# The last group's pair products through HBM in two halves on three queues, layer 1's output rounded straight from PSUM, and layer 2 in two other banks

## The chip, the cores and the metric

The kernel runs on one core of one Trainium2 chip (trn2). The metric is the device time of one execution in microseconds, lower is better. A profile is one execution seen by the hardware profiler; its span is the time from the first to the last instruction.

## The reference

A recommendation model's tower, all in float32, for a batch of 2048:

```
e = stack([tbl_f[ids[:, f]] for f in 26 tables], axis=1)          # (2048, 26, 128)
sd = einsum('bfd,bd->bf', e, dense)                               # 26 dot products
ss = einsum('bfd,bgd->bfg', e, e); pairs = ss[:, iu, ju]          # 325 dot products, f < g
h = concatenate([dense, sd, pairs, dense], axis=1)                # (2048, 607)
h = maximum(h @ W_top1 + b_top1, 0)                               # 512
h = maximum(h @ W_top2 + b_top2, 0)                               # 256
y = h @ W_top3                                                    # (2048, 1)
```

So each sample has 27 vectors of 128 (the dense one and 26 rows of tables), and 351 dot products of two of them.

## The kernel before

The 2048 samples go in 8 groups of 256 (`NGROUP`), each of two tiles of 128 samples. Ten of the tables have 1000 rows and are kept in SBUF; their rows are picked by one-hot matrices that VectorE makes (L701) and TensorE multiplies with the tables (`pick`, L414). The other 16 are gathered from HBM, one indirect DMA for 128 rows of one table, all issued by GpSimd one after the other (L396): 32 for each group, 256 in all. TensorE transposes the gathered rows (L433), and ScalarE and VectorE copy all 27 vectors of the samples into `ET`.

All matrices that must be exact are split into a rounded part `_hi` and a rest `_lo` (float32r), and a product is made of three: hi times hi, hi times lo, lo times hi.

**The gram products.** `gram` (L436) multiplies the 27 vectors of two samples with themselves, 8 units of 8 columns of samples for each group: units 0 to 3 are tile 0, units 4 to 7 tile 1. They alternate between the PSUM banks G0 and G1. ScalarE copies each unit into `G` in SBUF (L594). The dot products of one sample lie in a square of 27 by 27 on partitions, and layer 1 needs them as columns, with a row of `zT` for each pair. That turn is made through HBM: four DMAs write the squares (`write_squares`, L265 to L274, a block of 28 partitions each, 189 KB), and when all four have landed, 16 DMAs (`READS`, `read_pairs`, L276 to L289) read sweeps of up to 26 pairs back as rows of `zT`, in runs of 64 floats. SyncE's queue (SP) and ScalarE's issue two of the writes each. Of the reads of groups 0 to 6, SP issues 11 and ScalarE 5; of the last group (`act_reads`, L291) each issues 8.

**The tower.** When the reads have landed, ScalarE rounds `zT` to `zT_hi` (L621) and VectorE makes `zT_lo` (L731). TensorE's `layer1_dense` (L456, 12 matmuls, L465) needs only the dense features and stands behind the gram products; `layer1` (L468) has 24 matmuls with `zT_hi` (L474), then 12 with `zT_lo` (L480), into banks H0 (outputs m = 0, 1) and H1 (m = 2, 3). Then ScalarE makes relu of m = 0, 1 from PSUM into `h1T` (L628) and rounds it to `h1T_hi` (L633); VectorE makes `h1T_lo` (L737), then relu of m = 2, 3 (L743); ScalarE rounds this too, and VectorE makes its rest. `layer2` (L484) takes the first half of `h1T` (8 matmuls with hi, L496, then 4 with lo, L502), then the second half the same way. Its two outputs lie in H0 and G1. `layer3` (L507) follows, ScalarE copies the row of results and issues its store (L648, L652).

**Order.** The order of each engine's work is written out by hand in `group`. In groups 0 to 6, TensorE has a pick of the next group (16 matmuls) after layer 1 and another after layer 2, so it works while the other engines make `h1T`. The last group (7) has no next one: TensorE has nothing between `layer1_dense` and the arrival of `zT`, nor between layers 1 and 2. GpSimd has nothing to do after its last gather. `shared` is one SBUF buffer that holds `G` and later `h1T` and `h2T`. `bank_of` (L108), `USES` and `BEFORE` (L135 to L140) count the uses of each PSUM bank, from which the waits on banks are worked out.

Of the kernel before, what the change touches and what calls it, by code (L numbers as in the profile page):

```python
# [142 lines left out]
def build(nc, dense, idx, rows, gathered_tables, picked_tables, w1p, w1a, w1b, b1, w2, b2, w3,  # L143
          ident_in, vid_in, squares, y):
    with ExitStack() as ctx:
# [74 lines left out]
        z_cleared = sem("z_cleared")  # L220
        z_loaded = sem("z_loaded")
        z_hi_ready = sem("z_hi_ready")
        z_lo_ready = sem("z_lo_ready")
        x_hi_ready = sem("x_hi_ready")
        x_lo_ready = sem("x_lo_ready")

        h1_hi_ready = sem("h1_hi_ready")
        h1_lo_ready = sem("h1_lo_ready")
# [32 lines left out]
        def l1_out(m):  # L261

            return bank[bank_of(("L1", 0, m // 2))][:, (m % 2) * GROUP:(m % 2 + 1) * GROUP]

        def write_squares(eng, g, columns):  # L265
# [25 lines left out]
        def act_reads(g):  # L291

            return READS[1::2] if g + 1 == NGROUP else READS[2::3]

# [14 lines left out]
        def _(sync):  # L309
# [58 lines left out]
            for g in range(NGROUP):  # L368
                if g + 2 < NGROUP:
                    load_idx(g + 2)  # L370
                    load_dense(g + 2)
                write_squares(sync, g, (0, 1))
                read_pairs(sync, g, sync_reads(g))
# [27 lines left out]


        @block.tensor
        def _(pe):
# [63 lines left out]
            def layer1(g):  # L468

                pe.wait_ge(z_hi_ready, g + 1)  # L470
                for m in range(M1):
# [93 lines left out]
        def _(act):  # L565
# [19 lines left out]
            def copy_gram(g, units):  # L585


                for u in units:
                    b = bank_of(("G", g, u))
                    wait_full(act, "G", g, u)  # L590
                    if u == 0 and g:

                        act.wait_ge(squares_written, 16 * WRITES * g)
                    nc.scalar.activation(G[:, :, UNIT_P * u:UNIT_P * (u + 1)],  # L594
                                         bank[b][0:ROWS, 0:UNIT_P * PROWS].rearrange("m (k c) -> m c k", k=UNIT_P),
                                         ACT.Copy).then_inc(bank_empty[b], 1)

            def group(g, more):
# [11 lines left out]
                copy_gram(g, range(4, GUNITS))  # L610
                write_squares(act, g, (2, 3))
                if more:
                    copy_picked(g + 1, 0)
                    copy_picked(g + 1, 1)
                read_pairs(act, g, act_reads(g))
                if more:
                    copy_picked(g + 1, 2)
                    copy_rows(g + 1, range(NT))

                act.wait_ge(z_loaded, 16 * len(READS) * (g + 1))  # L620
                nc.scalar.activation(zT_hi[:, :, :], zT[:, :, :], ACT.Copy).then_inc(z_hi_ready, 1)  # L621
                if more:
                    copy_picked(g + 1, 3)

                b = bank_of(("L1", g, 0))
# [67 lines left out]
        def _(dve):  # L693
# [16 lines left out]
            def group(g, more):  # L710
# [8 lines left out]
                for run in DVE_RUNS:  # L719
# [9 lines left out]

                dve.wait_ge(z_hi_ready, g + 1)  # L730
                nc.vector.tensor_tensor(zT_lo[:, :, :], zT[:, :, :], zT_hi[:, :, :].bitcast(F32), op=ALU.subtract  # L731
                                        ).then_inc(z_lo_ready, 1)

                def h1_lo(u):
# [119 lines left out]
```

## Time and profile before

| | us |
|---|---|
| time, median of 3 runs | 364.74 (363.92 to 365.83) |
| the profiled execution: its own time | 363.74 |
| its span | 361.9 |
| TensorE's mean granted clock | 0.986 of full |
| busy: TensorE matmul, VectorE, ScalarE, GpSimd | 323.1, 262.3, 146.1, 247.7 |

The profiled execution took 1.84 us more than its span, and 1.0 us less than the median. TensorE's busy time is modelled, since its matmuls are pipelined. GpSimd's rows are the times in which it issues a gather, not those in which the data moves. In the rows below, PE is TensorE's matmuls, PEld its weight loads, DVE is VectorE, ACT ScalarE, POOL GpSimd, SP SyncE; a q behind an engine's name (SPq, ACTq) marks its issuing of a DMA.

### The profile page before, as it was taken

The numbers are of one execution on the slowest core, as the hardware profiler recorded it, in microseconds if no ns is written. First come the engines' busy times: TensorE is split into PE (matmuls) and PEld (weight loads), VectorE is DVE, ScalarE is ACT, GpSimd is POOL, SyncE is SP. The second block draws the span as 40 slices with busy tenths as digits, with TensorE's granted clock in tenths as the row PEclk, the third lists the DMA queues.
The fourth block names the chain that finished last, engine by engine and source line by source line (L and its number), as shares of the span: only waits on it lengthen the run. The fifth ranks groups of instructions, "written<-read, shape, count | busy, mean of one in ns | idle before, by whom it ended". The sixth has DMA issues, their size and how long they took to land.

```text
span 361.9 us, 10309 instructions
## 1 busy us (share of the span) xinstructions
PE 323.1 (89%) x4194; PEld 309.8 (86%) x4194; DVE 262.3 (72%) x745; ACT 146.1 (40%) x246; POOL 247.7 (68%) x260
## 2 busy tenths in 40 slices
PE   0776589999999999999999999999999999999255
PEld 0675479999999989999999999998999899997254
DVE  4999997978769577967698777967796868832012
ACT  2364554253525253435415452435343441536103
POOL 5777777777777777777777777777777777772000
PEclk9999999999999999999999999999999999999859
DMA  5999696573365436483459736454656345320310
GB/s 164 246 277 364 160 118 161 141 123 95 78 172 109 129 85 169 121 112 94 114 155 98 121 80 170 123 122 82 161 126 113 92 95 156 80 57 24 100 27 0
DMA packets 41559, 45.36 MB, mean 125 GB/s; under 512 B 21664, under 2 KB 34600, under 8 KB 41512
## 3 DMA queue, kind: packets, MB, share of 16 engines
q1 hardware_dynamic: 28021, 22.92, 30.7%
q0 software_dynamic: 8192, 16.79, 17.6%
q10 hardware_dynamic: 5299, 4.98, 4.7%
q8 instruction: 33, 0.54, 0.6%
q14 instruction: 14, 0.11, 0.1%
HBM read 38.47 MB, written 6.20 MB: 123 GB/s over the span
## 4 chain that ended last, share of the span: by engine, by line
POOL 63%; issue 21%; PE 9%; DMA 3%; ACT 1%; SPq 1%; DVE 1%; ACTq 0%; POOLq 0%
POOL E L396 63%; PE bank_H L474 2%; PE bank_E L414 2%; PE bank_G L451 2%; DMA squares<-shared 1%; SPq L287 1%; DMA E<-in_tbl,idx 1%; PE bank_H L480 1%; DMA idx<-in_idx 1%; DMA zT<-squares 1%; PE bank_H L496 0%; PE bank_T L433 0%; PE bank_G L496 0%; ACT h1T_hi L633 0%; PE bank_T L522 0%
## 5 line engine op out<-in xcount | busy, mean ns | idle before, releaser
L396 POOL DMA_INDIRECT E<-in_tbl,idx x256 | 247.5, 967 | 80.5 <-issue 77.9
L701 DVE TENSOR_SCALAR onehot<-rows,vid 128x256 fp32r<-128x256 int32 x640 | 200.0, 386 | 22.9 <-PE bank_E L414 18.6
L414 PE MATMUL bank_E<-onehot,table_hi 128*128 128x256 f32 x640 | 160.0, 289 | 20.9 <-DVE table_lo L783 20.9
L414 PE MATMUL bank_E<-onehot,table_lo 128*128 128x256 f32 x640 | 156.9, 284 | 0.0
L414 PEld LDWEIGHTS bank_E<-onehot,table_hi 128*128 128x128 f32 x640 | 123.6, 193 | 23.4 <-DVE table_lo L783 22.7
L414 PEld LDWEIGHTS bank_E<-onehot,table_lo 128*128 128x128 f32 x640 | 123.9, 194 | 0.0
L581 ACT ACTIVATE ET<-bank_E 128x512 f32<-128x512 f32 x40 | 32.8, 820 | 95.3 <-PE bank_E L414 92.3
L451 PEld LDWEIGHTS bank_G<-ET 128*54 128x54 f32 x2048 | 53.8, 130 | 7.3 <-issue 5.2
L451 PE MATMUL bank_G<-ET 128*54 128x54 f32 x2048 | 57.0, 214 | 1.3 <-DVE ET L708 0.9
L594 ACT ACTIVATE shared<-bank_G 119x432 f32<-119x432 f32 x64 | 34.0, 532 | 33.3 <-PE bank_G L451 28.8
L737 DVE TENSOR_TENSOR h1T_lo<-shared,h1T_hi 128x512 fp32r<-128x512 f32 x16 | 11.1, 693 | 33.4 <-ACT h1T_hi L633 33.4
L474 PE MATMUL bank_H<-zT_hi,w1p_hi 128*128 128x256 f32 (+1 forms) x96 | 24.7, 295 | 10.4 <-ACT zT_hi L621 10.4
L474 PEld LDWEIGHTS bank_H<-zT_hi,w1p_hi 128*128 128x128 f32 (+1 forms) x96 | 19.5, 203 | 10.6 <-ACT zT_hi L621 10.6
L474 PE MATMUL bank_H<-zT_hi,w1p_lo 128*128 128x256 f32 (+1 forms) x96 | 24.5, 292 | 0.0
L433 PE MATMUL bank_T<-ident,E 128*128 128x128 f32 x128 | 20.1, 280 | 0.3 <-DMA E<-in_tbl,idx 0.3
L474 PEld LDWEIGHTS bank_H<-zT_hi,w1p_lo 128*128 128x128 f32 (+1 forms) x96 | 19.5, 203 | 0.0
L572 ACT ACTIVATE ET<-bank_T 128x512 f32<-128x512 f32 (+1 forms) x32 | 18.8, 621 | 0.4
L708 DVE COPY ET<-bank_T 128x512 f32<-128x512 f32 x8 | 5.5, 692 | 18.4 <-PE bank_T L433 18.4
L731 DVE TENSOR_TENSOR zT_lo<-zT,zT_hi 128x768 fp32r<-128x768 f32 x8 | 7.7, 968 | 14.8 <-ACT zT_hi L621 14.8
L628 ACT ACTIVATE shared<-bank_H,b_sb 128x256 f32<-128x256 f32 x16 | 6.7, 471 | 24.6 <-PE bank_H L480 24.6
L666 ACT ACTIVATE table_hi<-shared 128x1024 fp32r<-128x1024 f32 x10 | 10.5, 1054 | 13.9 <-DMA shared<-in_tbl 13.9
L433 PEld LDWEIGHTS bank_T<-ident,E 128*128 128x128 f32 x128 | 14.2, 140 | 1.5 <-DMA E<-in_tbl,idx 0.6
(61 smaller groups left out, 293.8 us busy)
## 6 DMA issues: line engine op xcount, KB each, us to landing
rows<-in_rows SPq DMA_DIRECT2D x80, 128.0 KB, 5.8
shared<-in_tbl SPq DMA_DIRECT2D x10, 512.0 KB, 7.2
E<-in_tbl,idx POOLq DMA_INDIRECT x256
squares<-shared ACTq DMA_DIRECT2D x16, 189.0 KB
squares<-shared SPq DMA_DIRECT2D x16, 189.0 KB
zT<-squares SPq DMA_DIRECT2D x62, 26.0 KB
dense<-in_dense SPq DMA_DIRECT2D x8, 128.0 KB
E<-in_w1p ACTq DMA_DIRECT2D x1, 768.0 KB, 8.7
```

Source lines behind the costliest of these rows:

```text
L396: pool.indirect_dma_start(out=E[:, tile % ETILES, table, :], out_offset=None, in_=gathered_tables[table], in_offset=bass.IndirectOffsetOnA ...
L414: last = nc.tensor.matmul(bank[bank_of(("PICK", g, unit))][:, half * GROUP:(half + 1) * GROUP], part[:, k, c * D:(c + 1) * D], onehot[:, n ...
L433: last = nc.tensor.transpose(bank[b][:, k * P:(k + 1) * P], src, ident[:, :])
L451: last = nc.tensor.matmul(bank[b][r0:r0 + PROWS, k * PROWS:(k + 1) * PROWS], pair, pair, start=True, stop=True, tile_position=(0, r0))
L474: nc.tensor.matmul(l1_out(m), w[0:n, c, m * P:(m + 1) * P], zT_hi[0:n, c, :], start=False, stop=False)
L572: nc.scalar.activation(et_slots(u), t_rows(g, u), ACT.Copy).then_inc(bank_empty[bank_of(("T", g, u))], 1)
L581: nc.scalar.activation(ET[:, :, :, s:s + n], bank[b][:, 0:n * GROUP].rearrange("d (f j p) -> d p j f", f=n, j=NJ), ACT.Copy).then_inc(bank ...
L594: nc.scalar.activation(G[:, :, UNIT_P * u:UNIT_P * (u + 1)], bank[b][0:ROWS, 0:UNIT_P * PROWS].rearrange("m (k c) -> m c k", k=UNIT_P), AC ...
L666: nc.scalar.activation(table_hi[:, n, :], raw[:, n % STAGE, :], ACT.Copy).then_inc(hi_ready, 1)
L701: last = nc.vector.tensor_scalar(onehot[:, n % RING, c, :], rows_sb[n % ROWRING][:, :], vid[:, c:c + 1], None, op0=ALU.is_equal)
L731: nc.vector.tensor_tensor(zT_lo[:, :, :], zT[:, :, :], zT_hi[:, :, :].bitcast(F32), op=ALU.subtract).then_inc(z_lo_ready, 1)
L737: nc.vector.tensor_tensor(h1T_lo[:, half, :], h1T[:, half, :], h1T_hi[:, half, :].bitcast(F32), op=ALU.subtract).then_inc(h1_lo_ready, 1)
```

## The change

Three edits; two of them are in the last group alone.

1. In the last group (`LAST` = 7), the squares go to HBM as two halves, by tile. A new DRAM tensor `last_squares` and a new view `GL` of the buffer keep a tile's squares together, so each of a half's four writes has contiguous rows of 27 x 32 floats. SP issues all four writes of half 0 as soon as units 0 to 3 are copied, ScalarE all four of half 1 after units 4 to 7. Half 0 is read back by SP (12 of the 16 reads) and GpSimd (4), half 1 by SP (7), ScalarE (7) and GpSimd (2); a read now has runs of 32 floats, and there are 32 reads where there were 16. VectorE rounds half 0 of `zT`, ScalarE half 1, and VectorE makes the rests in two pieces. TensorE waits for half 0 of `zT` before `layer1_dense`, which doesn't use it.
2. In every group, ScalarE makes `h1T_hi` from PSUM in one step, with relu, and VectorE makes all of `h1T` from PSUM, outputs 2, 3 first. The new semaphore `h1_second` keeps ScalarE out of bank H1 until VectorE has read it.
3. Layer 2's two outputs lie in G0 and G1 where they lay in H0 and G1.

The diff, cut to its core:

```diff
+LAST = NGROUP - 1
+POOL_READS = (4, 2)
-    return {"G": (G0, G1) * (GUNITS // 2), "L1": (H0, H1B), "L2": (H0, G1), "L3": (T1,)}[kind][u]
+    return {"G": (G0, G1) * (GUNITS // 2), "L1": (H0, H1B), "L2": (G0, G1), "L3": (T1,)}[kind][u]
...
+        GL = shared[0:ROWS, 0:GCOLS].rearrange("q (t c p) -> q t c p", t=TILES, p=NQ)
...
+        def write_last_squares(eng, t):
+            wait_copied(eng, "G", LAST, range(t * GUNITS // TILES, (t + 1) * GUNITS // TILES))
+            for j in range(NJ):
+                h, k = divmod(j, PAIR)
+                r0 = TILE_COLS * h + SLOTS * k
+                eng.dma_start(last_squares[t, j, :, :, :], GL[r0:r0 + SQROWS, t, SLOTS * k:SLOTS * (k + 1), :]
+                              ).then_inc(half_written[t], 16)
+        def wait_last_pairs(eng, t):
+            eng.wait_ge(half_loaded[t], 16 * (len(READS) - POOL_READS[t]))
+            eng.wait_ge(half_loaded_pool[t], 16 * POOL_READS[t])
+        def read_last_pairs(eng, t, reads, loaded):
+            eng.wait_ge(half_written[t], 16 * WRITES)
+            eng.wait_ge(z_hi_ready, LAST)
+            eng.wait_ge(z_lo_ready, LAST)
+            cells = last_squares[t, :, :, :, :].rearrange("j s f q -> (s f) j q")
+            for c, row, cell, n in reads:
+                eng.dma_start(zT[row:row + n, c, :].rearrange("m (j t q) -> m j t q", j=NJ, t=TILES)[:, :, t, :],
+                              cells[cell:cell + (SLOTS + 1) * (n - 1) + 1:SLOTS + 1, :, :]
+                              ).then_inc(loaded[t], 16)
... SyncE, behind its loop over the groups
+            write_last_squares(sync, 0)
+            read_last_pairs(sync, 0, READS[POOL_READS[0]:], half_loaded)
+            read_last_pairs(sync, 1, READS[POOL_READS[1]::2], half_loaded)
... GpSimd, behind its gathers
+            for t in range(TILES):
+                read_last_pairs(pool, t, READS[:POOL_READS[t]], half_loaded_pool)
... TensorE, layer1_dense
+                if g == LAST:
+                    wait_last_pairs(pe, 0)
... TensorE, layer1, of the last group
+                    pe.wait_ge(half_z_hi_ready[0], 1)
+                    pe.wait_ge(half_z_hi_ready[1], 1)
... ScalarE, group
+                    write_last_squares(act, 1)
+                    read_last_pairs(act, 1, READS[POOL_READS[1] + 1::2], half_loaded)
+                    wait_last_pairs(act, 1)
+                    nc.scalar.activation(tile_columns(zT_hi[:, :, :], 1), tile_columns(zT[:, :, :], 1), ACT.Copy
+                                         ).then_inc(half_z_hi_ready[1], 1)
...
-                for m in (0, 1):
-                    last = nc.scalar.activation(h1T[:, m, :], l1_out(m), ACT.Relu, bias=b1_sb[:, m:m + 1])
-                last.then_inc(bank_empty[b], 1)
                 for u in (0, 1):
-                    wait_copied(act, "L1", g, [u])
-                    half = slice(2 * u, 2 * u + 2)
-                    nc.scalar.activation(h1T_hi[:, half, :], h1T[:, half, :], ACT.Copy).then_inc(h1_hi_ready, 1)
+                    if u == 1:
+                        act.wait_ge(h1_second, g + 1)
+                    for m in (2 * u, 2 * u + 1):
+                        last = nc.scalar.activation(h1T_hi[:, m, :], l1_out(m), ACT.Relu, bias=b1_sb[:, m:m + 1])
+                    last.then_inc(h1_hi_ready, 1)
... VectorE, group
+                    wait_last_pairs(dve, 0)
+                    nc.vector.tensor_copy(tile_columns(zT_hi[:, :, :], 0), tile_columns(zT[:, :, :], 0)
+                                          ).then_inc(half_z_hi_ready[0], 1)
+                    for t in range(TILES):
+                        dve.wait_ge(half_z_hi_ready[t], 1)
+                        last = nc.vector.tensor_tensor(tile_columns(zT_lo[:, :, :], t), tile_columns(zT[:, :, :], t),
+                                                       tile_columns(zT_hi[:, :, :].bitcast(F32), t), op=ALU.subtract)
+                    last.then_inc(z_lo_ready, 1)
...
-                h1_lo(0)
-                wait_full(dve, "L1", g, 1)
-                for m in (2, 3):
-                    last = nc.vector.tensor_scalar(h1T[:, m, :], l1_out(m), b1_sb[:, m:m + 1], 0.0,
-                                                   op0=ALU.add, op1=ALU.max)
-                last.then_inc(bank_empty[bank_of(("L1", g, 1))], 1)
+                wait_full(dve, "L1", g, 1)
+                h1_full(1).then_inc(h1_second, 1)
+                dve.wait_ge(h1_hi_ready, 2 * g + 1)
+                h1_full(0).then_inc(bank_empty[bank_of(("L1", g, 0))], 1)
+                wait_copied(dve, "L1", g, [0])
+                h1_lo(0)
+                dve.wait_ge(h1_second, g + 1)
+                dve.wait_ge(h1_hi_ready, 2 * g + 2)
+                dve.sem_inc(bank_empty[bank_of(("L1", g, 1))], 1)
                 h1_lo(1)
```

`h1_full(u)` is the pair of `tensor_scalar` (add the bias, maximum with 0) that L743 had for m = 2, 3, now for m = 2u, 2u + 1.

## Rows read from the trace of the kernel before

**Rows 1.** The page's chain that ended last: shares of the span by engine.
```profile
POOL 63%; issue 21%; PE 9%; DMA 3%; ACT 1%; SPq 1%; DVE 1%; ACTq 0%; POOLq 0%
```
**Rows 2.** That chain in order of time: start, duration, what; from 307 us on.
```profile
307.38 2.52 DMA E<-in_tbl,idx
...
318.41 1.92 PE bank_E L414 x16
...
336.57 5.34 DMA squares<-shared
...
344.84 1.81 DMA zT<-squares
```
**Rows 3.** Waits from 50 to 330 us: total, times, longest.
```profile
PE bank_H L433 <- DMA E<-in_tbl,idx: 1.6, 1, 1.6
```
**Rows 4.** Timeline, last group: gram copies, the issuing of writes and reads, the rounding.
```profile
330.58 0.53 ACT L594 ACTIVATE shared<-bank_G 119x432 f32<-119x432 f32 x1 [0.27 <-PE bank_G L451]
...
335.59 0.53 ACT L594 ACTIVATE shared<-bank_G 119x432 f32<-119x432 f32 x1 [0.27 <-PE bank_G L451]
336.19 0.75 SPq L273 DMA_DIRECT2D squares<-shared  x2
336.20 0.85 ACTq L273 DMA_DIRECT2D squares<-shared  x2
341.93 3.29 SPq L287 DMA_DIRECT2D zT<-squares  x8
341.93 3.09 ACTq L287 DMA_DIRECT2D zT<-squares  x8
346.67 0.84 ACT L621 ACTIVATE zT_hi<-zT 128x768 fp32r<-128x768 f32 x1 [10.54 <-DMA zT<-squares]
```
**Rows 5.** Busy time by stretch: PE, PEld, DVE, ACT, POOL, clock, DMA share, GB/s.
```profile
337.00:340.40 3.40, 0.15 (x2) 0.00 (x0) 0.00 (x0) 0.00 (x0) 0.00 (x0) 1.00 0.79 205
340.40:341.90 1.50, 0.00 (x0) 0.00 (x0) 0.00 (x0) 0.00 (x0) 0.00 (x0) 0.83 0.08 32
343.00:346.00 3.00, 0.00 (x0) 0.00 (x0) 0.00 (x0) 0.00 (x0) 0.00 (x0) 0.50 0.50 110
```
**Rows 6.** The same view (same columns): layer 1 of the last group.
```profile
347.56:351.57 4.01, 4.01 (x19) 4.01 (x19) 0.94 (x1) 0.00 (x0) 0.00 (x0) 0.50 0.00 0
351.57:353.85 2.28, 2.28 (x19) 2.11 (x18) 0.00 (x0) 0.63 (x2) 0.00 (x0) 0.99 0.00 0
```
**Rows 7.** Timeline, last group: from layer 1's output to layer 2.
```profile
353.22 0.84 ACT L628 ACTIVATE shared<-bank_H,b_sb 128x256 f32<-128x256 f32 x2 [5.71 <-PE bank_H L480]
354.09 0.63 ACT L633 ACTIVATE h1T_hi<-shared 128x512 fp32r<-128x512 f32 x1
354.75 0.69 DVE L737 TENSOR_TENSOR h1T_lo<-shared,h1T_hi 128x512 fp32r<-128x512 f32 x1 [6.25 <-ACT h1T_hi L633]
...
355.36 0.87 DVE L743 TENSOR_SCALAR shared<-bank_H,b_sb 128x256 f32<-128x256 f32 x2
...
356.26 0.63 ACT L633 ACTIVATE h1T_hi<-shared 128x512 fp32r<-128x512 f32 x1 [1.55 <-DVE shared L743]
...
356.94 0.39 PE L496 MATMUL bank_H<-h1T_hi,w_hi 128*128 128x256 f32 x1 [0.52 <-ACT h1T_hi L633]
```
**Rows 8.** The page's costliest groups: GpSimd's gathers.
```profile
L396 POOL DMA_INDIRECT E<-in_tbl,idx x256 | 247.5, 967 | 80.5 <-issue 77.9
```
**Rows 9.** Timeline at 16 us: a gather beside an operation of VectorE between tiles in SBUF.
```profile
16.34 1.23 DVE L783 TENSOR_TENSOR table_lo<-shared,table_hi 128x1024 fp32r<-128x1024 f32 x1 [0.59 <-ACT table_hi L666]
...
16.94 1.45 POOL L396 DMA_INDIRECT E<-in_tbl,idx  x1 [0.30 <-issue]
```
**Rows 10.** Timeline, start of the kernel: TensorE's first matmuls.
```profile
9.48 0.58 PE L414 MATMUL bank_E<-onehot,table_hi 128*128 128x256 f32 x1 [9.48 <-DVE table_lo L783]
...
13.25 0.29 PEld L414 LDWEIGHTS bank_E<-onehot,table_hi 128*128 128x128 f32 x1 [0.28 <-issue]
...
13.79 0.29 PE L414 MATMUL bank_E<-onehot,table_hi 128*128 128x256 f32 x1
```

More of the change, by code:

```diff
@@ L143, in build @@
 def build(nc, dense, idx, rows, gathered_tables, picked_tables, w1p, w1a, w1b, b1, w2, b2, w3,
-          ident_in, vid_in, squares, y):
+          ident_in, vid_in, squares, last_squares, y):
     with ExitStack() as ctx:
@@ L221, in build @@
         z_loaded = sem("z_loaded")
+        half_written = [sem(f"half_written{t}") for t in range(TILES)]
+        half_loaded = [sem(f"half_loaded{t}") for t in range(TILES)]
+        half_loaded_pool = [sem(f"half_loaded_pool{t}") for t in range(TILES)]
+        half_z_hi_ready = [sem(f"half_z_hi_ready{t}") for t in range(TILES)]
         z_hi_ready = sem("z_hi_ready")
@@ L225, in build @@
         x_lo_ready = sem("x_lo_ready")
+        h1_second = sem("h1_second")
         h1_hi_ready = sem("h1_hi_ready")
@@ L263, in l1_out, with tile_columns @@
             return bank[bank_of(("L1", 0, m // 2))][:, (m % 2) * GROUP:(m % 2 + 1) * GROUP]
+        def tile_columns(x, t):
+            return x.rearrange("d c (j t q) -> d c j t q", j=NJ, t=TILES)[:, :, :, t, :]
+        def write_last_squares(eng, t):
[17 more added lines that the diff above has]
+                              ).then_inc(loaded[t], 16)
         def write_squares(eng, g, columns):
@@ L291, in act_reads @@
         def act_reads(g):
-            return READS[1::2] if g + 1 == NGROUP else READS[2::3]
+            return READS[2::3]
         def sync_reads(g):
@@ L371, in _ @@
                     load_dense(g + 2)
-                write_squares(sync, g, (0, 1))
-                read_pairs(sync, g, sync_reads(g))
+                if g < LAST:
+                    write_squares(sync, g, (0, 1))
+                    read_pairs(sync, g, sync_reads(g))
                 load_next_rows(range(NX * (g + 2) - 1, NX * (g + 3) - 1))
+            write_last_squares(sync, 0)
+            read_last_pairs(sync, 0, READS[POOL_READS[0]:], half_loaded)
+            read_last_pairs(sync, 1, READS[POOL_READS[1]::2], half_loaded)
             sync.wait_ge(y_stored, NGROUP * 16)
@@ L468, in layer1 @@
             def layer1(g):
-                pe.wait_ge(z_hi_ready, g + 1)
+                if g < LAST:
+                    pe.wait_ge(z_hi_ready, g + 1)
+                else:
+                    pe.wait_ge(half_z_hi_ready[0], 1)
+                    pe.wait_ge(half_z_hi_ready[1], 1)
                 for m in range(M1):
@@ L593, in copy_gram @@
                         act.wait_ge(squares_written, 16 * WRITES * g)
-                    nc.scalar.activation(G[:, :, UNIT_P * u:UNIT_P * (u + 1)],
-                                         bank[b][0:ROWS, 0:UNIT_P * PROWS].rearrange("m (k c) -> m c k", k=UNIT_P),
+                    units_per_tile = GUNITS // TILES
+                    p = UNIT_P * (u % units_per_tile)
+                    out = GL[:, u // units_per_tile, :, p:p + UNIT_P] if g == LAST else \
+                        G[:, :, UNIT_P * u:UNIT_P * (u + 1)]
+                    nc.scalar.activation(out, bank[b][0:ROWS, 0:UNIT_P * PROWS].rearrange("m (k c) -> m c k", k=UNIT_P),
                                          ACT.Copy).then_inc(bank_empty[b], 1)
@@ L610, in group @@
                 copy_gram(g, range(4, GUNITS))
-                write_squares(act, g, (2, 3))
                 if more:
+                    write_squares(act, g, (2, 3))
                     copy_picked(g + 1, 0)
                     copy_picked(g + 1, 1)
-                read_pairs(act, g, act_reads(g))
-                if more:
+                    read_pairs(act, g, act_reads(g))
                     copy_picked(g + 1, 2)
                     copy_rows(g + 1, range(NT))
-                act.wait_ge(z_loaded, 16 * len(READS) * (g + 1))
-                nc.scalar.activation(zT_hi[:, :, :], zT[:, :, :], ACT.Copy).then_inc(z_hi_ready, 1)
+                    act.wait_ge(z_loaded, 16 * len(READS) * (g + 1))
+                    nc.scalar.activation(zT_hi[:, :, :], zT[:, :, :], ACT.Copy).then_inc(z_hi_ready, 1)
+                else:
+                    write_last_squares(act, 1)
[3 more added lines that the diff above has]
+                                         ).then_inc(half_z_hi_ready[1], 1)
                 if more:
                     copy_picked(g + 1, 3)
-                b = bank_of(("L1", g, 0))
                 wait_full(act, "L1", g, 0)
-                for m in (0, 1):
-                    last = nc.scalar.activation(h1T[:, m, :], l1_out(m), ACT.Relu, bias=b1_sb[:, m:m + 1])
-                last.then_inc(bank_empty[b], 1)
                 for u in (0, 1):
-                    wait_copied(act, "L1", g, [u])
-                    half = slice(2 * u, 2 * u + 2)
-                    nc.scalar.activation(h1T_hi[:, half, :], h1T[:, half, :], ACT.Copy).then_inc(h1_hi_ready, 1)
+                    if u == 1:
[3 more added lines that the diff above has]
+                    last.then_inc(h1_hi_ready, 1)
                 b = bank_of(("L2", g, 0))
@@ L728, in group @@
                 onehots([3, 4, 5, 6, 7, 8, 9])
-                dve.wait_ge(z_hi_ready, g + 1)
-                nc.vector.tensor_tensor(zT_lo[:, :, :], zT[:, :, :], zT_hi[:, :, :].bitcast(F32), op=ALU.subtract
-                                        ).then_inc(z_lo_ready, 1)
+                if more:
+                    dve.wait_ge(z_hi_ready, g + 1)
+                    nc.vector.tensor_tensor(zT_lo[:, :, :], zT[:, :, :], zT_hi[:, :, :].bitcast(F32), op=ALU.subtract
+                                            ).then_inc(z_lo_ready, 1)
+                else:
+                    wait_last_pairs(dve, 0)
[6 more added lines that the diff above has]
+                    last.then_inc(z_lo_ready, 1)
                 def h1_lo(u):
@@ L738, in h1_lo, with h1_full @@
                                             op=ALU.subtract).then_inc(h1_lo_ready, 1)
-                h1_lo(0)
-                wait_full(dve, "L1", g, 1)
-                for m in (2, 3):
-                    last = nc.vector.tensor_scalar(h1T[:, m, :], l1_out(m), b1_sb[:, m:m + 1], 0.0,
-                                                   op0=ALU.add, op1=ALU.max)
-                last.then_inc(bank_empty[bank_of(("L1", g, 1))], 1)
+                def h1_full(u):
+                    for m in (2 * u, 2 * u + 1):
+                        last = nc.vector.tensor_scalar(h1T[:, m, :], l1_out(m), b1_sb[:, m:m + 1], 0.0,
+                                                       op0=ALU.add, op1=ALU.max)
+                    return last
+                wait_full(dve, "L1", g, 1)
[3 more added lines that the diff above has]
+                wait_copied(dve, "L1", g, [0])
+                h1_lo(0)
+                dve.wait_ge(h1_second, g + 1)
+                dve.wait_ge(h1_hi_ready, 2 * g + 2)
+                dve.sem_inc(bank_empty[bank_of(("L1", g, 1))], 1)
                 h1_lo(1)
```

4 lines of the change are left out of this document (3 added, 1 removed).

## The prediction

> **What bounds the kernel now.** I read the chain that ended last first. Up to 307 us it is GpSimd issuing gathers, 63% of the span [rows 1]; the gather issued at 307.38 lands 2.52 us later [rows 2], and TensorE has waited 1.6 us for it [rows 3]. So what the other engines lose by less than 1.6 us before 307 us costs nothing. From there to the end every step is on the path, and the change lies there.
>
> The last group's part of the chain is a stretch in which all engines wait for DMAs [rows 4]. ScalarE's copy of unit 3 ends at 330.58 + 0.53 = 331.11, that of unit 7 at 335.59 + 0.53 = 336.12. The four writes are issued by 336.20 + 0.85 = 337.05 and all have landed at 341.93. The reads are issued from 341.93 to about 345.2, have landed at 346.67, and after 0.84 us of rounding layer 1 starts, at 347.56. From the last copy's end to layer 1 are 11.44 us. What fills them is in the busy time by stretch [rows 5]: the DMA engines move the writes from about 337.0 to 340.4, then 1.5 us pass until the issuers see them landed, and during the reads they are busy for only half the time, since two queues issue eight reads each at 3.29 / 8 = 0.41 us (SP) and 3.09 / 8 = 0.39 us (ScalarE) [rows 4]. So the reads are bound by issuing.
>
> Layer 1 then runs its first 4.01 us at a granted clock of 0.50, which is the 1.2 GHz level, 19 matmuls at 0.211 us; afterwards at 0.99 they take 2.28 / 19 = 0.12 us [rows 6]. TensorE has had nothing to do since 337.15 [rows 5]. The low clock costs 19 x 0.09 = 1.7 us. Behind it ScalarE and VectorE hand `h1T` back and forth, from 353.22 to 356.94, before layer 2's second half can start [rows 7].
>
> **Part 1a: half 0's writes.** They wait for the copy that ends at 331.11, 5.0 us ahead of now. Four on one queue take 4 x 0.41 = 1.6 us (331.2 to 332.8). The engines' 3.4 us of moving [rows 5] become 1.7 for half the bytes, begin 0.8 us behind the first issue as now, so end near 333.8; with the 1.5 us seen today they have landed at 335.3. Bounds: 335.0, and 337.7 if the whole 4.9 us from last issue to landing (337.05 to 341.93) stay.
>
> **Part 1b: half 0's reads.** SP has 12 at 0.41 = 4.9 us, to 340.2. GpSimd has 4. The trace shows no plain DMA from GpSimd; the nearest row is its gather: 967 ns and about 0.3 us between two [rows 8], a spacing of 1.25 us, so 5.0 us, to 340.3. Its gather lands 2.52 - 0.95 = 1.57 us after issuing ends [rows 2]; SP's last read lands 346.67 - 345.2 = 1.5 us after. Half 0 is there at 341.9. Only VectorE's rounding and the dense matmuls wait for it.
>
> **Part 1c: half 1.** ScalarE issues four writes at 0.85 / 2 each, to 337.9, 0.85 us later than now. By the working of 1a they land 4.1 us after 336.2, at 340.3; half 0's reads are on the same DMA engines meanwhile, and I take 341.0. Bounds 340.3 and 342.8. Its reads: SP (free at 340.2) 7 x 0.41, to 343.9; ScalarE 7 x 0.39, to 343.7; GpSimd 2 x 1.25 = 2.5, to 343.5. Landed at 345.4, against 346.67. Runs are 128 bytes, no longer 256, and twice as many; the engines are half idle now [rows 5], so I give that nothing in the sum, and up to 1 us in the range. What is late next: all three queues end within 0.4 us of each other.
>
> Rounding half of `zT`: 0.63 us for 512 columns [rows 7] and 0.84 for 768 [rows 4] give 0.52 for 384. Layer 1 starts at 345.4 + 0.57 = 346.0. **Gain 1.6 us** (bounds: none, and 2.3 with half 1 landed at 340.3). VectorE's rests are off the path: half 0's is made during the wait, half 1's (about 0.5 us) ends beside the 24 matmuls that need only `zT_hi`.
>
> By the Trainium skill, "SBUF — State Buffer", section "SBUF: two separate sides", VectorE's copy of fp32 between tiles in SBUF locks GpSimd out of writing descriptors. The trace has a stretched gather beside such an operation of VectorE, 1.45 us where 0.95 is usual [rows 9]. VectorE's copy of half 0 falls at 341.9, into GpSimd's last two reads; by the page's rule they end some 0.5 us later, 344.0 + 1.57 = 345.6, and the sum would be 0.2 worse.
>
> **Part 1d: the moved wait.** Twelve dense matmuls go from 335.5 to 342.0; behind them on TensorE there is only layer 1, which can't start before 346.0, and at the low clock they take 12 x 0.211 = 2.5 us, to 344.5. They cost nothing while they end before 346.0. What they may give is the clock. Now it rises 4.0 us after layer 1's first matmul [rows 6]. At the kernel's start it rose between 13.28 and 13.79, about 4.1 us after the first matmul at 9.48, across a pause of 0.3 us [rows 10]. If the pause from 344.5 to 346.0 does no more harm than that one, it rises near 346.0 and the 1.7 us are gone; if the pause voids the early matmuls, nothing is gained. I take a rise 1.3 us into layer 1, in which 6 matmuls run slowly (0.5 us): **gain 1.2 us**, bounds 0 and 1.7.
>
> **Part 2: `h1T`.** Now, from H0 full at 353.17: ScalarE 0.84 and 0.63, VectorE 0.69 and 0.87, ScalarE 0.63, to TensorE at 356.94, then 12 matmuls (1.4 us), 358.35 [rows 7]. After, on the same axis: the first half of `h1T_hi` is there 0.66 us earlier (one ScalarE step less), but its rest is later. VectorE starts when H1 is full, 6 matmuls later at 353.9, and makes 0.87 (m = 2, 3), 0.87 (m = 0, 1), 0.69: 356.4 with the steps between. Then 4 matmuls, 8 and 4, in all 16 x 0.12 = 1.9 us: 358.3. The second half of `h1T_hi` is ready at 355.7, no longer in the way. So **0.0**, bounds 0.2 either way: a wait of ScalarE's becomes one of VectorE's. In groups 0 to 6 VectorE works 0.87 us more and ScalarE 0.42 less; TensorE reaches the low matmuls a pick (1.92 us [rows 2]) and 8 matmuls (0.94) after layer 1, while VectorE needs 2.5 us: about even. Nor would a stall of 0.1 before 307 us show, by the 1.6 us above.
>
> **Part 3: banks.** G0 was emptied long before. H0 is no longer reused at once, so VectorE can read it late. Nothing.
>
> **Sum.** 1.6 + 1.2 + 0.0 = 2.8 us off the profiled execution's 363.74: 360.9. The median is 364.74, 1.0 above that execution; off the median it is 361.9, which I give. A measurement of this kernel tells some 0.5% (1.8 us) from no change: faster is below 362.9, slower above 366.6.
>
> **The rivals.**
> *The pause voids the early matmuls* (22%). The clock rises 4 us after layer 1's own start as now, gain 1.6 alone: 363.1. For it: the pause is 1.5 us where the only one seen is 0.3. This lies on both sides of the 0.5% line, mostly within.
> *The halves land as late as the whole* (13%). The writes keep 4.9 us from last issue to landing: half 0 at 337.7, SP's 12 reads to 342.6, half 1's to 345.5, landed 347.0, layer 1 at 347.6: nothing gained, the clock's 1.2 alone, 363.5. By the Trainium skill, "DMA: Bandwidth & Descriptors", section "Rules for kernel authors", small transfers should be made into one large one and a third issuing engine brings no bandwidth, only issue time. Rows 5 agree for the reads, which are issue-bound, and leave it open for the writes.
> *GpSimd's plain DMAs are dear* (10%), the one that ends slower. GpSimd has six behind 335.3, all on the path. With p us each, layer 1 starts at 335.3 + 6p + 1.3 + 0.57. At p = 1.25 (the gather) this is hidden by SP. It reaches 347.56 at p = 1.73, eats the clock's 1.2 too at 1.93, and is over 0.5% slower from 2.2. At 2.5, twice the gather, layer 1 starts at 352.2: 364.74 + 4.6 - 1.2 = 368.1. For it: each is 104 separate runs where a gather is 128 rows, in a pattern of three dimensions. Against: the count is no larger.
>
> **How the numbers follow.** The forecast has 52%; its own range is 360.2 to 362.9 (all best ends together give 2.3 + 1.7 + 0.2 = 4.2, 360.5, and the runs differ by some tenths besides). Slower cases and unnamed ones have 3%. Below 362.9: 52, 10 of the first rival, 2 of the second: 0.64. Within: 12, 11 and 1: 0.24. Above 366.6: 9 of the third and 3 unnamed: 0.12. The range must leave out no more than 2 in 10: 360.2 to 364.6 takes in the first two rivals and the spread of 1 us that the runs show, and leaves out the dear DMAs and the edges.
>
> **What would show it.** Half 0's reads start near 335.3 and half 1's near 341.0; `zT`'s second rounding starts near 345.4, takes 0.52; GpSimd's rows in the tail are spaced 1.25 us. The dense matmuls stand at 342; the stretch behind layer 1's start shows 0.5 for about 1.3 us. TensorE idles some 1.3 us between layer 2's first hi and lo matmuls, for VectorE. It is wrong if GpSimd's DMAs end last, if the writes' landing doesn't shrink, or if the clock rises no sooner after layer 1's start.

## The result and the profile after

The changed kernel takes 362.20 us (median of 20 runs, 359.88 to 364.71), the kernel before 365.22 in the same runs (363.23 to 366.95). The ratio is 0.9914, 95% interval 0.9893 to 0.9935: 3.1 us less, between 2.4 and 3.9. The ratios here and below leave out executions that took over 1.5% more than the fastest of the same kernel, and the medians don't: halves alone had three of them among its 12 (367.87, 375.62 and 1086.91 us), the warm kernel one among its 6 (536.72), two queues and more on GpSimd two each.

The profiled execution took 364.04 us, its span 362.2, which is 0.3 more than that of before. So the two traces can't be compared by their ends. Up to the last gram copy they run the same work but for `h1T` and layer 2's banks, and that copy ends at 338.59 where it ended at 336.12; more on this below. From there on the changed trace is shorter: 362.2 - 338.59 = 23.6 us to the end, against 361.9 - 336.12 = 25.8. I call this stretch the tail; it is what the change is about.

The tail's issuing, compare [rows 4]. ScalarE's timeline of the changed kernel (start, duration, engine and line, operation; in brackets how long it had idled before, and for what):

```profile
332.98 0.53 ACT L650 ACTIVATE shared<-bank_G 119x432 f32<-119x432 f32 x1 [0.27 <-PE bank_G L496]
...
338.06 0.53 ACT L650 ACTIVATE shared<-bank_G 119x432 f32<-119x432 f32 x1 [0.27 <-PE bank_G L496]
338.68 1.65 ACTq L285 DMA_DIRECT2D last_squares<-shared  x4
342.38 2.62 ACTq L300 DMA_DIRECT2D zT<-last_squares  x7
347.00 0.52 ACT L679 ACTIVATE zT_hi<-zT 128x384 fp32r<-128x384 f32 x1 [8.41 <-DMA zT<-last_squares]
```

The timeline of SP's queue in the same kernel:

```profile
333.59 1.73 SPq L285 DMA_DIRECT2D last_squares<-shared  x4
336.85 8.78 SPq L300 DMA_DIRECT2D zT<-last_squares  x19
```

And that of GpSimd:

```profile
337.12 2.44 POOL L300 DMA_DIRECT2D zT<-last_squares  x4 [6.23 <-DMA last_squares<-shared]
342.64 1.24 POOL L300 DMA_DIRECT2D zT<-last_squares  x2 [3.08 <-DMA last_squares<-shared]
```

SP issues half 0's writes 0.08 us behind unit 3's copy and sees them landed at 336.85, before unit 7's copy ends. Its 19 reads then fill it without a gap to 345.63, 0.46 us each; ScalarE is done at 345.00 and GpSimd at 343.88, with 0.61 us for each read. So SP's queue ends last.

Layer 1 of the changed kernel, in the busy time by stretch (columns as in [rows 5]; compare [rows 6]):

```profile
347.67:352.41 4.74, 4.74 (x22) 4.74 (x23) 0.45 (x1) 0.00 (x0) 0.00 (x0) 0.50 0.00 0
```

It starts 9.08 us after the last copy, where it was 11.44. But the clock stays at 0.50 for 4.74 us, until 352.41, longer than the 4.01 of before, although the dense matmuls run right ahead of it. TensorE's timeline of the changed kernel, where it waits for half 0's pairs until 344.29:

```profile
344.29 0.55 PE L513 MATMUL bank_H<-xT_hi,w1d_hi 128*128 128x256 f32 x1 [6.27 <-DMA zT<-last_squares]
...
347.67 0.55 PE L526 MATMUL bank_H<-zT_hi,w1p_hi 128*128 128x256 f32 x1 [0.48 <-ACT zT_hi L679]
```

The last of the twelve starts at 346.77 and ends about 0.5 us before layer 1 starts. And `h1T` (compare [rows 7]), first ScalarE's timeline of the changed kernel:

```profile
353.62 0.84 ACT L690 ACTIVATE h1T_hi<-bank_H,b_sb 128x256 fp32r<-128x256 f32 x2 [6.10 <-PE bank_H L532]
355.25 0.84 ACT L690 ACTIVATE h1T_hi<-bank_H,b_sb 128x256 fp32r<-128x256 f32 x2 [0.79 <-DVE shared L811]
```

VectorE's timeline of it:

```profile
354.34 1.66 DVE L811 TENSOR_SCALAR shared<-bank_H,b_sb 128x256 f32<-128x256 f32 x4 [6.22 <-PE bank_H L532]
356.03 1.29 DVE L806 TENSOR_TENSOR h1T_lo<-shared,h1T_hi 128x512 fp32r<-128x512 f32 x2
```

And TensorE's:

```profile
356.78 0.74 PE L554 MATMUL bank_G<-h1T_lo,w_hi 128*128 128x256 f32 x4 [1.04 <-DVE h1T_lo L806]
```

ScalarE has the second half ready at 356.09, but TensorE's next matmul in order is one with `h1T_lo`, for which it idles 1.04 us; VectorE's four operations from PSUM and the subtraction are the chain. From ScalarE's first read of H0 to the end are 8.58 us, against 8.68.

### The profile page after: what moved, and what is told of

Same layout as the page of the kernel before. It is cut to its first block, busy times and chain, and to the rows that moved or that the text cites. A ratio compares the mean times of both kernels' runs of the same rounds, so it can differ in the third digit from the quotient of the medians.

```text
span 362.2 us, 10370 instructions
## 1 busy us (share of the span) xinstructions
PE 326.0 (90%) x4194; PEld 313.3 (86%) x4194; DVE 269.5 (74%) x763; ACT 142.3 (39%) x246; POOL 253.8 (70%) x266
## 4 chain that ended last, share of the span: by engine, by line
PE 67%; POOL 17%; issue 6%; DMA 5%; SPq 2%; DVE 1%; ACT 1%
PE bank_E L459 32%; POOL E L439 17%; PE bank_G L496 11%; PE bank_H L526 6%; DMA E<-in_tbl,idx 4%; PE bank_G L548 3%; PE bank_T L478 3%; PE bank_H L532 3%; PE bank_H L513 2%; SPq L300 2%; PE bank_G L554 2%; PE bank_H L478 2%; PE bank_G L478 1%; PE bank_T L566 1%; DMA idx<-in_idx 1%
## 5 line engine op out<-in xcount | busy, mean ns | idle before, releaser
L439 POOL DMA_INDIRECT E<-in_tbl,idx x256 | 250.0, 977 | 80.4 <-issue 76.8
L459 PE MATMUL bank_E<-onehot,table_hi 128*128 128x256 f32 x640 | 161.9, 291 | 16.8 <-DVE table_lo L862 16.8
L459 PE MATMUL bank_E<-onehot,table_lo 128*128 128x256 f32 x640 | 158.7, 287 | 0.0
L459 PEld LDWEIGHTS bank_E<-onehot,table_hi 128*128 128x128 f32 x640 | 125.2, 196 | 18.5 <-DVE table_lo L862 17.9
L459 PEld LDWEIGHTS bank_E<-onehot,table_lo 128*128 128x128 f32 x640 | 125.3, 196 | 0.0
L811 DVE TENSOR_SCALAR shared<-bank_H,b_sb 128x256 f32<-128x256 f32 x32 | 13.3, 478 | 22.9 <-PE bank_H L532 22.9
L690 ACT ACTIVATE h1T_hi<-bank_H,b_sb 128x256 fp32r<-128x256 f32 x32 | 13.4, 470 | 31.3 <-PE bank_H L532 25.0
L548 PE MATMUL bank_G<-h1T_hi,w_hi 128*128 128x256 f32 x64 | 15.8, 282 | 0.3 <-issue 0.3
L548 PE MATMUL bank_G<-h1T_hi,w_lo 128*128 128x256 f32 x64 | 15.8, 281 | 0.0
```

Of the source, the lines that this page charges most:

```text
L439: pool.indirect_dma_start(out=E[:, tile % ETILES, table, :], out_offset=None, in_=gathered_tables[table], in_offset=bass.IndirectOffsetOnA ...
L459: last = nc.tensor.matmul(bank[bank_of(("PICK", g, unit))][:, half * GROUP:(half + 1) * GROUP], part[:, k, c * D:(c + 1) * D], onehot[:, n ...
L548: nc.tensor.matmul(bank[bank_of(("L2", g, u))][:, 0:GROUP], w[:, c, u * P:(u + 1) * P], h1T_hi[:, c, :], start=(c == 0 and w is w2_hi), st ...
L690: last = nc.scalar.activation(h1T_hi[:, m, :], l1_out(m), ACT.Relu, bias=b1_sb[:, m:m + 1])
```

## The experiments

The tail has three parts: from the last gram copy's end to layer 1's first matmul, from there to ScalarE's first read of H0, and from that to the end. The first is DMAs, the second the clock, the third `h1T` and layer 2. For every kernel, worked out from its profile, in us, with how long the clock stayed low behind layer 1's first matmul:

| kernel | ratio to before (95%) | last copy ends | to layer 1 | to H0 full | to the end | tail | clock low |
|---|---|---|---|---|---|---|---|
| before | 1 | 336.12 | 11.44 | 5.66 | 8.68 | 25.8 | 4.06 |
| the change | 0.9914 (0.9893 to 0.9935) | 338.59 | 9.08 | 5.95 | 8.58 | 23.6 | 4.74 |
| the change, once more | one run | 337.61 | 8.94 | 6.43 | 8.62 | 24.0 | 5.84 |
| halves alone | 0.9913 (0.9871 to 0.9955) | 337.33 | 9.21 | 4.96 | 8.70 | 22.9 | 2.54 |
| `h1T` and banks alone | 0.9988 (0.9956 to 1.0021) | 336.28 | 11.40 | 5.80 | 8.52 | 25.7 | 4.38 |
| no dense wait | 0.9892 (0.9841 to 0.9942) | 341.01 | 9.04 | 5.36 | 8.59 | 23.0 | 3.40 |
| no dense wait, again | one run | 338.81 | 8.90 | 5.21 | 8.58 | 22.7 | 3.10 |
| two queues | 0.9932 (0.9904 to 0.9961) | 339.04 | 11.35 | 5.70 | 8.51 | 25.6 | 4.20 |
| more on GpSimd | 0.9927 (0.9896 to 0.9958) | 338.65 | 8.86 | 5.46 | 8.53 | 22.9 | 3.68 |
| VectorE beside GpSimd | one run | 336.02 | 9.02 | 5.06 | 8.60 | 22.7 | 2.80 |
| pause filled | 0.9883 (0.9815 to 0.9951) | 337.87 | 9.40 | 4.85 | 8.58 | 22.8 | 2.50 |
| warm | 0.9824 (0.977 to 0.9878) | 336.75 | 8.62 | 3.80 | 8.53 | 20.9 | 0 |
| more on GpSimd, warm | 0.9883 (0.9844 to 0.9922) | 340.28 | 8.96 | 3.79 | 8.57 | 21.3 | 0 |
| warm, layer 2 reordered | 0.9835 (0.9783 to 0.9887) | 338.44 | 8.72 | 3.79 | 7.95 | 20.5 | 0 |

The last copy's end varies from 336.0 to 341.0 between executions that do nearly the same work up to it. That is as much as the effects that are looked for, so ratios have wide intervals, and the parts of the tail tell the kernels apart better. Most kernels have one profile, so a part is one look at it. I set the two measures side by side: the gain by the ratio, taken off the median of before in the same runs, and the gain in the tail, off the 25.8 of before. For eight of the ten kernels with a ratio the tail's gain lies within the interval. The exceptions are two queues (0.2 in the tail, 1.4 to 3.5 by the ratio) and, by little, the change itself (2.2 and 1.8 in its two profiles, 2.4 to 3.9 by the ratio). So part of what the medians gained isn't explained by the tail.

**Which part of the change.** Halves alone is the changed kernel with layer 2 in H0 and G1, as in the diff, and with ScalarE's and VectorE's `h1T` as in the kernel before; the other kernel has these two edits on the kernel before.

```diff
-    return {"G": (G0, G1) * (GUNITS // 2), "L1": (H0, H1B), "L2": (G0, G1), "L3": (T1,)}[kind][u]
+    return {"G": (G0, G1) * (GUNITS // 2), "L1": (H0, H1B), "L2": (H0, G1), "L3": (T1,)}[kind][u]
...
```

> The last group's halves on three queues alone; h1T and layer 2's banks as in the kernel before. My theory: nearly the whole gain is here. From the last gram copy's end to layer 1's first matmul some 9.1 us (11.44 before, 9.08 in the changed kernel), from H0 full to the last matmuls as before (5.7 us), ratio to before about 0.992 (362.3 beside 365.2). Rival, h1T gives a real part of the gain: ratio 0.995 or more.

> The new h1T and layer 2's banks alone; the last group's squares as before. My theory: a wait of ScalarE's became one of VectorE's, the tail from H0 full to the end shorter by 0.1 to 0.2 us, ratio 0.999 to 1.001. Rival 1, h1T is worth 0.7 us (one ScalarE step less): ratio 0.998. Rival 2, VectorE's longer block of operations with two operands in SBUF stretches GpSimd's gathers in every group: gathers busy for 2 us more in all and ratio 1.003 or more.

With the halves alone layer 1 starts 9.21 us after the last copy, and the ratio is the whole change's (the rival's 0.995 is just inside its interval). `h1T` alone gives 0.9988, which is no change, and its third part is 8.52 where it was 8.68. Rival 1's 0.7 us is out by the profile. Rival 2's ratio of 1.003 or more is outside the interval, and GpSimd's gathers are busy for 248.0 us in this profile, 247.5 in that of before. A smaller loss isn't excluded: over all profiles the gathers are busy for 247.5 and 248.4 us with the old `h1T`, and for 247.6 to 250.6 in the twelve with the new.

**What the moved wait does.**

```diff
-                if g == LAST:
-                    wait_last_pairs(pe, 0)
```

> The changed kernel, TensorE doesn't wait for half 0 before the dense matmuls, so they run right behind the gram products. If the moved wait gives nothing (the clock rises some 4 to 5 us after layer 1's own start with it too, as the changed kernel's profile shows), the ratio is the changed kernel's, 0.991 to 0.993. If the dense matmuls at 344 do raise the clock earlier in part of the executions, this one is slower than the changed kernel by 0.5 to 1.5 us in the median: ratio 0.994 to 0.996.

> A second look at the kernel without the moved wait, for the clock: low for 3.4 to 4.7 us of layer 1 if nothing ahead of layer 1 helps (4.1, 4.4 and 3.4 so far without dense matmuls ahead of it, 4.7, 2.5, 3.7, 2.8 and 4.2 with them).

Without the wait the clock is low for 3.40 and 3.10 us of layer 1 (the second just below the expected 3.4 to 4.7), and 4.06 and 4.38 in the two kernels without halves: 3.7 in the mean. With the dense matmuls ahead of layer 1 it is low for 4.74, 5.84, 2.54, 4.20, 3.68 and 2.80: 4.0 in the mean. The ratio doesn't fall short of the changed kernel's either. The dense matmuls gain nothing that these runs can show; the time at which the clock rises varies by 3 us between executions, whatever ran before.

**Is it the pause?** Four matmuls into a free bank, ahead of the waits of the last group's layer 1, close the pause between the dense ones and layer 1.

```diff
+            def filler(count):
+                for _ in range(count):
+                    nc.tensor.matmul(bank[T0][:, 0:GROUP], w1p_hi[:, 0, 0:P], xT_hi[:, :], start=True, stop=True)
...
+                    filler(4)
```

> The changed kernel with 4 matmuls that nobody reads between the dense ones and layer 1, so that TensorE's pause there (0.7 us) is closed. The clock has risen 2.5 to 4.7 us after layer 1's first matmul so far, with the dense matmuls before it and without. If the pause is what voids them, it now rises within 4.7 us of the first dense matmul, that is at most 1.4 us after layer 1's start, layer 1's first bank is full within 4.5 us (5.0 to 6.0 in the runs with the pause), and the tail from the last gram copy is 22.1 us or less. If it isn't the pause, 2.5 to 4.7 us and a tail of 22.7 to 23.6.

TensorE's timeline of this kernel:

```profile
343.72 0.55 PE L518 MATMUL bank_H<-xT_hi,w1d_hi 128*128 128x256 f32 x1 [6.43 <-DMA zT<-last_squares]
...
346.42 1.05 PE L504 MATMUL bank_T<-xT_hi,w1p_hi 128*128 128x256 f32 x4
347.27 0.41 PE L532 MATMUL bank_H<-zT_hi,w1p_hi 128*128 128x256 f32 x1
...
349.81 0.28 PE L532 MATMUL bank_H<-zT_hi,w1p_hi 128*128 128x256 f32 x1
```

TensorE works without a gap from 343.72, and a matmul takes 0.41 us until 349.6, 0.28 from 349.81 on: the clock rose 6.0 us after the first of them and 2.5 after layer 1's start. I had expected it within 4.7. So closing the pause didn't bring the rise to layer 1's start either, in this one look; my figure of 4 us, from two rises, was too short for this stretch. Whether the pause does harm besides stays open.

**What the clock is worth.** 50 such matmuls behind the last gram products and 12 behind the dense ones.

> The changed kernel, with 50 matmuls that nobody reads (a free bank, 128x128 by 256) behind the last gram products and 12 more behind the dense ones, so that TensorE has work while the pairs go through HBM. Prices the clock: if it holds at full level, layer 1's 36 matmuls take 4.3 us where they took 6.5, and the kernel is faster than the changed one by 2.0 to 2.5 us: ratio 0.985 to 0.987. If the clock falls all the same, or the matmuls delay layer 1, 0.991 or more.

The busy time by stretch of this kernel (columns as in [rows 5]), from the last copy's end to layer 1, and from there to H0 full:

```profile
336.75:345.37 8.62, 8.03 (x71) 7.86 (x71) 1.03 (x3) 0.52 (x2) 2.20 (x4) 1.00 0.42 85
345.37:349.17 3.80, 3.80 (x32) 3.80 (x33) 0.45 (x1) 0.00 (x0) 0.00 (x0) 1.00 0.02 4
```

The clock is 1.00 to the end, and from layer 1's start to H0 full are 3.80 us where the changed kernel has 5.95 and 6.43. The tail is 20.9 us, 2.7 less than the changed kernel's and 4.8 less than that of before. The ratio, 0.9824, is a little better than the 0.985 to 0.987 expected; it makes 6.4 us less than before, between 4.5 and 8.4, so the tail's 4.8 is within it.

**What the third queue is worth.** No reads are issued by GpSimd, and no waits for them are left.

```diff
-POOL_READS = (4, 2)
+POOL_READS = (0, 0)
...
```

> The changed kernel without GpSimd's reads: SP issues all 16 of half 0 and 8 of half 1, ScalarE 8 of half 1. My theory, the reads are bound by the issuing queues: SP's 24 reads at 0.46 us end 9.2 us after the last gram copy, layer 1 starts 11.2 us after it (9.1 with GpSimd, 11.44 in the kernel before), ratio 0.996 to 0.998. Rival, the DMA engines bind: layer 1 within 9.6 us, ratio 0.992 to 0.993.

The timeline of SP's queue in this kernel:

```profile
337.43 10.93 SPq L299 DMA_DIRECT2D zT<-last_squares  x24
```

SP's 24 reads take 10.93 us, 0.46 each as before, and layer 1 starts 11.35 us after the last copy, 11.44 without any halves. So by the profile the halves need the third queue: they double the number of reads, and two queues lose there what the early writes gain. The ratio doesn't confirm it. It is 0.9932, 2.5 us less than before (1.4 to 3.5) where the tail is 0.2 less; 0.992 to 0.993 was the rival's figure, and the interval overlaps the changed kernel's. Where those 2 us come from is open. The other half of the pair, a third queue without halves, wasn't run: six reads on each of two queues and four on GpSimd, in place of eight and eight, would end some 0.8 us earlier by [rows 4] (two reads at 0.41), which is an estimate.

> The changed kernel with more reads on GpSimd: 7 of half 0 and 4 of half 1 (before 4 and 2), SP 9 and 5, ScalarE 7. At 0.61 us for each of GpSimd's and 0.46 of SP's, all queues end 6.4 to 6.6 us after the last gram copy, layer 1 starts 8.5 to 8.8 us after it (9.1). If GpSimd's own landing (2.2 us from its issue) is the later one, 8.8; if the DMA engines bind, 9.1 or more.

Its edit gives `POOL_READS` (7, 4), SP 9 and 5 and ScalarE 7. Layer 1 starts 8.86 us after the last copy, near the 8.8 expected if GpSimd's reads end last; SP is done 0.6 us earlier than GpSimd. That is 0.1 to 0.2 us sooner than in the changed kernel's two profiles, as little as those two differ, so a gain isn't shown.

> That division of the reads with the idle matmuls of the warm kernel. The two gains add if they are independent: from the last gram copy to the end 20.6 us (25.8 in the kernel before, 23.6 in the changed one, 21.0 in the warm one), ratio about 0.981, no worse than the warm kernel's 0.9824. If the added matmuls delay layer 1 once the pairs come earlier, it is no better than the warm one.

Layer 1 starts at 8.96 here, where the warm kernel has 8.62 with the reads divided as in the change, and the tail is 21.3. The expectation missed by 0.7 us. Most of the 0.34 us is in the landing of half 1's writes: 3.86 us after their first issue here, 3.49 in the warm kernel, 3.70 in the changed one, for the same four writes. From that landing to layer 1 are 5.0 us in both of these kernels, so the new division gave nothing here.

**Does VectorE hold up GpSimd's reads?** Once half 0's squares have landed, VectorE works between places in SBUF.

```diff
+                    src = E[:, 1, 0:8, :]
+                    for out in (E[:, 1, 8:16, :], E[:, 2, 0:8, :]):
+                        nc.vector.tensor_copy(out, src)
+                    for out in (E[:, 0, 0:8, :], E[:, 0, 8:16, :]):
+                        nc.vector.tensor_tensor(out, src, src, op=ALU.subtract)
```

> The changed kernel; once half 0's squares have landed, VectorE runs two copies of 1024 columns between places in SBUF and two subtractions with both operands in SBUF, beside GpSimd's four reads of half 0. What they compute is read by nobody. If such operations keep GpSimd from writing descriptors, its four reads take the length of VectorE's operations instead of 2.44 us (4 us or more), and half 0 is there later. If not, they stay at 0.61 us each.

VectorE's timeline of this kernel:

```profile
334.51 1.32 DVE L798 COPY E<-E 128x1024 f32<-128x1024 f32 x2 [1.84 <-DMA last_squares<-shared]
335.74 2.34 DVE L800 TENSOR_TENSOR E<-E 128x1024 f32<-128x1024 f32 x2
```

And GpSimd's:

```profile
334.67 2.44 POOL L300 DMA_DIRECT2D zT<-last_squares  x4 [6.28 <-DMA last_squares<-shared]
```

GpSimd's four reads take 2.44 us beside them, exactly as without; by the expectation's condition it would have been 4 us or more. This is one profile. The rule of the Trainium skill that the prediction weighed ("SBUF — State Buffer", "SBUF: two separate sides"), that a copy of fp32 within SBUF keeps GpSimd from writing descriptors, does not show for these DMAs; the measurement decides. The stretched gather of [rows 9], which the prediction set beside this rule, is another case: VectorE's operation there is a subtraction with two operands in SBUF, not a copy.

**Layer 2's order.** The warm kernel, with both halves' `h1T_hi` matmuls ahead of both halves' `h1T_lo`:

```diff
+                for half in (0, 1):
+                    chunks = (2 * half, 2 * half + 1)
                     pe.wait_ge(h1_lo_ready, 2 * g + half + 1)
```

> The warm kernel with layer 2's matmuls in another order in every group: both halves with h1T_hi, then both with h1T_lo. TensorE idled 1.0 us for VectorE between the first hi and lo matmuls; the second half of h1T_hi is there earlier than the first half's rest. If VectorE's chain is what layer 2 waits for, 8 matmuls (0.94 us) move into that pause and the part from H0 full to the end shrinks from 8.53 to about 7.85; tail 20.3 us. If not, 8.5.

Its busy time from ScalarE's first read of H0 to the end (columns as in [rows 5]):

```profile
350.95:358.90 7.95, 5.02 (x34) 3.66 (x32) 3.44 (x7) 2.53 (x6) 0.00 (x0) 1.00 0.00 0
```

The third part is 7.95 us, 0.6 less, as expected to a tenth. This kernel has the shortest tail, 20.5 us. By the ratios it and the warm one can't be told apart; both lie below the change's interval (up to 0.9887 and 0.9878, where the change's begins at 0.9893). The third warm kernel, with more on GpSimd, overlaps it (0.9844 to 0.9922).

> The changed kernel once more, for a second profile of it: from the last gram copy to layer 1 9.0 to 9.1 us, from H0 full to the end 8.6, the tail 22.7 to 23.6 by the clock alone; the copy's end anywhere from 336 to 341.

The parts came out as expected but for the clock, 5.84 us low, so the tail is 24.0 where at most 23.6 was expected. In the changed kernel's two profiles the parts without the clock sum to 17.66 and 17.56 us, against 20.12 before.

## Why the prediction was right, and where it wasn't

The time (361.9 forecast, 362.2 measured), the sign and the range held. Two of the three terms were off, in opposite directions, so part of the agreement is luck. And one of the signs that the prediction named for being wrong came true: the clock rose no sooner after layer 1's start.

- **The view of the bound held.** The tail's DMAs were what could be shortened, and the reads were bound by issuing: 0.43 to 0.46 us each on SP where it doesn't wait between them, 24 of them in 10.93 us.
- **Parts 1a to 1c, gain 1.6: it was 2.4** (11.44 to 9.08). The mechanism was right, the landing of the writes was mis-sized. Half 0 landed 3.26 us after its first issue (4.1 taken), half 1 after 3.70 (4.8 taken for half 1's). SP's pace was a little worse (0.46 for 0.41). GpSimd's reads were cheaper, 0.61 us, half of the gather's 1.25 that I took for them, but SP's end last, so this gave nothing in the changed kernel. The rival in which the halves land as late as the whole is out, and so is the one in which GpSimd's plain DMAs are dear.
- **Part 1d, gain 1.2: it was none.** This is the step that failed: "If the pause from 344.5 to 346.0 does no more harm than that one, it rises near 346.0." The first rival had the outcome, a clock as late as before. But its reason, the pause, isn't shown: with the pause closed the clock took 6.0 us. What decides when the clock rises stays open. What the runs show in the forecast's place is that the rise comes 2.5 to 5.8 us after layer 1's start, in no order with what ran ahead, and that the clock stayed up only where TensorE was kept busy through the wait (8.03 of 8.62 us in the warm kernel). The level itself was sized about right: 1.7 us forecast for 4.0 us low, and 5.66 - 3.80 = 1.86 measured.
- **Part 2, 0.0: about 0.1 us**, from 8.68 and 8.70 with the old `h1T` to 8.51 to 8.62 with the new. The wait of VectorE that takes the place of ScalarE's is there, 1.04 us at the forecast place, and the reordered layer 2 shows that it bound.
- **Part 3**, nothing: no run speaks against it, none tests it alone.
- **The slack before 307 us was misread.** "TensorE has waited 1.6 us for it [rows 3]" takes a wait from elsewhere: that one is a wait before a transpose into bank H and lies ahead of 230 us. For the gather of 307.38 it waited 0.3 us, in bank T (309.99). So the prediction's 1.6 us of slack isn't there, only 0.3. GpSimd and TensorE are near a tie over that stretch. The chain that ended last is 63% GpSimd's in the kernel before, but 67% TensorE's in the changed kernel and 75% in the warm one. That the `h1T` edit cost nothing that can be measured is shown by its own runs (0.9988, 0.9956 to 1.0021), not by this slack.
- **Sum.** By the parts 2.4 + 0.1 = 2.5 us, at the lower end of the measured 2.4 to 3.9; the remaining 0.6 of the median's 3.1 has no place in the tail and is open.
- **The weighed rule** would have cost 0.2 us. In the changed kernel's first profile VectorE's rounding came after GpSimd's last read was issued (343.96 and 343.88), so it could do nothing there. In the second it fell beside the last two reads, and they took 1.28 us for 1.24. The test above found no such cost either.

## What to carry to other kernels

In a stretch where every engine waits for small DMAs, count the issues on each queue: by the profiles the halves moved layer 1 forward only with a third, idle queue taking reads too. Measure an engine's plain DMA before costing it by another kind: here it was half. And where TensorE waits some microseconds before a burst that is on the path, matmuls that nobody reads, placed throughout the wait, were worth the low clock's whole price (1.2 to 2.6 us of layer 1 here, by how long it had stayed low), while a few useful ones moved next to the burst gave nothing that these runs can show.

## What was not expected of the hardware

The last copy's end varies by 5 us between executions of nearly the same instructions. Two things go with it. The first is GpSimd's gathers: over the fourteen profiles they are busy for 247.5 to 250.6 us in all (250.0 in the changed kernel's first). The last one starts between 327.4 and 330.5, always 79.7 to 80.0 us later than that sum, and in eleven profiles the last copy ends 8.6 to 9.0 us behind its start.

Some of the gathers are stretched. Of the changed kernel's 256, the 13 that took over 1.2 us all began while VectorE ran an operation with two operands in SBUF, as in [rows 9]; 22 others that began so stayed below it, 17 of them at 1.05 or less, as nearly all outside. At 163.63, for one, a gather of 1.27 us begins within the subtraction that makes `h1T_lo` (163.40, two operations in 1.29 us). The same holds in all fourteen profiles: all 136 gathers over 1.2 us began beside such an operation. The gather reads its indices from SBUF; GpSimd's plain reads, which don't, were not stretched by the same kind of operation; but only the last two of the four began beside it, and about half of the gathers that begin so aren't stretched either, so this says little. What decides which gathers are hit was not tried.

The second is the clock in the body of the kernel. In three profiles the last copy ends 9.8 to 11.1 us behind the last gather's start: no dense wait, more on GpSimd with the warm matmuls, and layer 2 reordered. They are the three in which the clock fell to half once more between 272 and 279 us, after TensorE had idled 1.6 to 2.8 us for a gather. The busy time by stretch (columns as in [rows 5]) of no dense wait, where it had idled 2.80 us until 274.12:

```profile
274.00:278.00 4.00, 3.88 (x21) 3.88 (x22) 0.52 (x2) 1.07 (x2) 3.09 (x4) 0.62 0.53 116
```

And of the changed kernel, where it had idled 0.8 us:

```profile
274.00:278.00 4.00, 4.00 (x36) 4.00 (x35) 3.23 (x10) 0.83 (x1) 3.08 (x4) 1.00 0.43 86
```

In two queues it idled 2.4 us for a gather in the same stretch and kept its clock, so the idling alone doesn't decide. Besides this, in eleven profiles the clock fell to half in the kernel's first 50 us or so as well (mean granted clock 0.69 between 30 and 34 us in the changed kernel's, 1.00 in that of before). That added next to nothing at the end: the last gather's start follows the gathers' busy time within 0.3 us with and without it.
